# A graph layer and a mixture of experts on one core: direct column sums, a carried count row, row loads ahead of weights, and one expert's results on another engine

## The chip, the cores and the metric

One core of a Trainium2 chip. The metric is the time of one execution on the device, in microseconds; shorter is better. The engines are named as in the profile: PE (TensorE matmuls) and PEld (its weight loads), DVE (VectorE), ACT (ScalarE), POOL (GpSimd), and SP, which here only issues DMAs. Each engine works through its own instruction list in order and waits on semaphores.

## What is computed

The input is x, 3125 nodes of 256 features, and 50000 edges sorted by destination. All numbers are float32. Two layers with residuals:

```python
x = x + gnn(layernorm(x), edges)
x = x + ffn(layernorm(x))

def gnn(x):                                     # n = 3125, E = 50000
    dinv = rsqrt(1 + number of incoming edges)
    xw   = x @ conv_weight
    out  = segment_sum(dinv[row] * dinv[col] * xw[row], col) + conv_bias + x @ self_weight + bias
    mean, var = column mean and variance of out over all nodes
    return relu((out - mean) * rsqrt(var + 1e-5) * gamma + beta) + x

def ffn(x):                                     # 8 experts, capacity 489 rows each
    probs = softmax(x @ gate_w + gate_b)
    idx   = argmax(probs)                       # one expert for each row
    pos   = running count of rows of that expert
    y     = relu(rows @ w1[e] + b1[e]) @ w2[e] + b2[e]     # 256 -> 1024 -> 256
    return nan_to_num(y * probs[idx])           # rows beyond the capacity give 0
```

## The kernel before, in words

The rows lie in 25 tiles of 125 (`NT`, `NP`). Everything is one program with hand-written instruction lists for the five engines (`block.sync`, `block.gpsimd`, `block.scalar`, `block.tensor`, `block.vector`); the order of each list and the semaphores are all that sets the schedule. float32 matmuls are made of three products: an operand is split into a high part (`_hi`, a copy to fp32r on ACT) and a low part (`_lo`, a subtraction on DVE).

**First tiles (lines 394 to 420, 505 to 530, 600 to 700, 830 to 925, 1150 to 1300).** SP loads the edges and x in five groups of five tiles. DVE finds with PE's help where each chunk of 5 nodes has its edges (`past_b`, `in_b`, `less`, `first`), and POOL gathers those key spans (`kg`) once `first_ready` and the stored keys are there. The layer norm's statistics of group g are `norms(g)`; the root of the variance is ACT's `root(g)`. Tiles 0 to 4 are normed by ACT, the others by POOL. For each tile PE turns the normed rows (`turn_h`), ACT and DVE take the high and low part (`copy_hT`, `low_hT`), and PE multiplies by both weight matrices at once (`times_w`, 512 columns). In between, DVE splits the gathered keys into row, column and offset (`kw_bf`, `kr_bf`, `kv_bf`), PE turns them (after tiles `W_AT` and `RV_AT`), and after tile `DEG_AT` PE counts the edges of each node; ACT's root and DVE's reciprocal give `dinv`. Tiles before `DIRECT` park their product in `Y`, and are scaled by `dinv` later as messages (`high_messages` on ACT, `low_messages` on DVE); from tile `DIRECT` on the product goes from PSUM straight into the messages `YS`. Some parked tiles are taken in between (`OLD_HIGH`, `OLD_LOW`), the rest after tile 24. The one-hot tables that build the adjacency of tiles 0 and 1 are made at the places `ONEHOTS` lists; the adjacency of tile 0 is built in seven pieces from tile `BUILD_AT` on.

**Aggregation (lines 925 to 957, 690 to 712, 540 to 560, 1310 to 1350).** For each of the 25 destination tiles PE multiplies the adjacency (125 x 125 for each source tile) with the messages, 25 matmuls of 512 columns, with the next tile's adjacency built in between. DVE finishes the tile (`finish_tile`: two operations into `Y`, then `z_done`). For the batch norm it subtracts a shift three tiles behind (`deviate`, into `dev`, two buffers), ACT squares it (`square`), and POOL adds both to `acc` (`accumulate`), for tiles 0 to 22 (`BY_POOL` = 23). `deviate(t)` waits until POOL is done with tile t - 2.

**Column sums and batch norm (lines 966 to 997, 1410 to 1427).** After the aggregation PE turns the first two pairs (`turn_z`), then multiplies `acc`, the shift and the `dev` of tiles 23 and 24 by ones (`column_sums`), one output column each; every float32 matmul here is two passes in the trace. DVE and ACT make gains and lifts of it.

**Routing (lines 735 to 775, 1000 to 1075, 1428 to 1495).** The tiles are taken in 13 pairs; in turn i PE does `turn_back(i)`, `turn_z(i + 2)`, `logits(i - 2)`, `turn_h2(i - 1)`. Every two pairs form a group n (7 groups, the last has 3 tiles). At turn z + 1, where z is the pair behind the group, DVE picks each row's expert (`choose(n)`, ending with `pick`, line 1468) and PE counts (`count_tokens(n)`): a matmul of ones for every earlier tile (`add`, line 1049), one with an upper triangle (line 1059), and the adds inside the group. One turn later, at z + 2, DVE turns counts into slots (`place(n)`, lines 1477 to 1482). POOL then scatters the rows to `dispatched_rows` in HBM, one indirect DMA for each tile (line 585). SP has meanwhile written x to `out`.

**Experts (lines 425 to 470, 715 to 725, 775 to 822, 1078 to 1140, 1497 to 1570).** SP's list behind the sums is: weights of expert 0; x to `out`; weights of expert 1; wait for all scatters; rows (`R`) of experts 0 and 1, then their tails (the rest of a row: token, logits, residual). From expert 2 on the rows, weights and tail of an expert come as buffers are free. For each expert PE turns the rows (`turn_rows`, 8 transposes), ACT and DVE split them (`high_rows`, `low_rows`), and PE runs the hidden layer (8 steps of 6 matmuls, ACT's relu and copy, DVE's `low_hidden`) and the second layer (`add_hidden`). During the next expert's time ACT scales the four result blocks of 123 rows from PSUM (`take_result`, line 795), DVE makes them finite and adds the residual (`finish`, six operations, lines 1530 to 1537), and POOL scatters them to `out` (line 596). Expert 6's results are taken by ACT behind expert 7's hidden layer and finished on all four blocks at once; expert 7's are finished block by block.

## Time and profile before

| What | |
|---|---|
| Median of 3 runs | 577.13 us (576.3 to 577.18) |
| The profiled execution | 577.1 us, span 575.4 us, 8409 instructions |
| Mean granted TensorE clock | 0.900 of full speed |
| PE busy | 505.3 us, 88% of the span |
| DVE, ACT, POOL busy | 393.6, 304.3, 219.4 us (68%, 53%, 38%) |
| Aggregation matmuls (line 938) | 625, 158.8 us, 402 ns each |
| DMA | 50.75 MB, mean 88 GB/s |

The span runs from the first to the last instruction; the time outside it belongs to the launch. A busy share says how long an engine had something in hand, not that it set the end. Which wait sets the end is read in the chain of waits (followed back from the last instruction) and, stage by stage, in the timeline. In a row of the timeline the bracket gives the idle time of that engine ahead of the instruction and the instruction whose end closed it. Starts are us from the start of the span.

### The profile page before, as it was taken

How to read it: one execution, taken by the hardware profiler on the slowest of the kernel's cores; microseconds unless marked ns; L12 is line 12 of the kernel's file. 1: busy time of each engine (PE TensorE's matmuls, PEld its weight loads, DVE VectorE, ACT ScalarE, POOL GpSimd, SP SyncE). 2: the span in 40 equal slices, each digit the busy share in tenths (PEclk: the TensorE clock that was granted, in tenths of full speed). 3: DMA queues.
4: the chain of work that ended last, by engine and by line, in shares of the span. 5: the costliest groups of instructions: out<-in, count | busy, mean ns of one | idle time of the engine just before them, and what ended most of it. 6: DMA issues, size and time to landing. Idle time of an engine off the chain costs nothing.

```text
span 575.4 us, 8409 instructions
## 1 busy us (share of the span) xinstructions
PE 505.3 (88%) x3145; PEld 436.3 (76%) x3145; DVE 393.6 (68%) x646; ACT 304.3 (53%) x582; POOL 219.4 (38%) x164
## 2 busy tenths in 40 slices
PE   2688998999999999996999970799999999999980
PEld 2466776888888888885799960697989989899870
DVE  6598789998888888822554541244767867678683
ACT  2566773555555555542555430457585765957620
POOL 4678237764444444440034462000032150331525
PEclk9999999999999999997555555799999999999995
DMA  8600049200000000001437667520182562835201
GB/s 219 127 1 1 1 157 332 88 2 1 1 0 1 1 2 2 0 1 45 156 79 168 149 149 222 139 74 9 65 243 72 168 169 86 238 86 169 66 13 27
DMA packets 43297, 50.75 MB, mean 88 GB/s; under 512 B 11433, under 2 KB 34968, under 8 KB 43256
## 3 DMA queue, kind: packets, MB, share of 16 engines
q1 hardware_dynamic: 30536, 40.60, 24.5%
q0 software_dynamic: 12144, 9.08, 6.7%
q10 hardware_dynamic: 576, 0.52, 0.4%
q8 instruction: 25, 0.41, 0.3%
q14 instruction: 16, 0.13, 0.1%
HBM read 29.79 MB, written 22.23 MB: 90 GB/s over the span
## 4 chain that ended last, share of the span: by engine, by line
PE 71%; DVE 11%; issue 6%; ACT 5%; DMA 4%; POOL 2%; SPq 0%; POOLq 0%; DVEq 0%; ACTq 0%
PE PS L938 23%; PE PS L892 6%; PE PS L1111 4%; PE PS L1113 4%; PE PS L1112 4%; PE PS L1035 4%; PE PS L1097 4%; PE PS L1098 4%; PE PS L1099 4%; DMA R<-dispatched_rows 2%; PE PS L1007 2%; PE PS L1019 2%; PE PS L872 2%; PE PS L1049 2%; DVE OHR L1276 1%
## 5 line engine op out<-in xcount | busy, mean ns | idle before, releaser
L938 PE MATMUL PS<-YS,A 125*125 125x512 f32 x625 | 158.8, 402 | 3.3 <-DVE XY L1318 2.5
L662 ACT ACTIVATE A<-PS 125x500 fp32r<-125x500 f32 (+1 forms) x175 | 90.0, 597 | 83.4 <-PE PS L892 83.4
L938 PEld LDWEIGHTS PS<-YS,A 125*125 125x125 f32 x625 | 111.5, 186 | 28.1 <-issue 3.9
L596 POOL DMA_INDIRECT out<-yb,tok_i x32 | 51.0, 1593 | 170.1 <-issue 103.8
L1504 DVE TENSOR_TENSOR hid_lo<-hid,hid_hi 128x492 fp32r<-128x492 f32 x64 | 42.8, 668 | 52.3 <-ACT hid_hi L792 52.3
L787 ACT ACTIVATE hid<-PS,b1c 128x492 f32<-128x492 f32 x64 | 42.8, 669 | 57.8 <-PE PS L1099 50.8
L1111 PE MATMUL PS<-w_hi,hid_hi 128*123 128x256 f32 x256 | 73.1, 286 | 0.0
L1113 PE MATMUL PS<-w_hi,hid_lo 128*123 128x256 f32 x256 | 71.9, 281 | 0.0
L1112 PE MATMUL PS<-w_lo,hid_hi 128*123 128x256 f32 x256 | 71.8, 280 | 0.0
L548 POOL TENSOR_TENSOR acc<-acc,dev 125x512 f32<-125x512 f32 x23 | 35.4, 1538 | 82.0 <-ACT dev L699 82.0
L1276 DVE TENSOR_TENSOR OHV<-vT,lane_v 128x3150 bf16<-128x3150 bf16 x25 | 65.7, 2627 | 0.0
L1276 DVE TENSOR_TENSOR OHR<-rT,lane_r 128x3150 bf16<-128x3150 bf16 x25 | 47.7, 1907 | 16.3 <-PE PS L892 16.2
L1097 PE MATMUL PS<-buf_hi,w_hi 128*128 128x492 f32 x128 | 50.0, 391 | 3.2 <-issue 2.4
L892 PEld LDWEIGHTS PS<-OHV,OHR 128*125 128x125 bf16 x625 | 45.9, 138 | 8.9 <-DVE OHV L1276 0.4
L585 POOL DMA_INDIRECT dispatched_rows<-XY,slot_i x25 | 31.8, 1271 | 53.7 <-DVE slot_i L1482 48.2
L1098 PE MATMUL PS<-buf_lo,w_hi 128*128 128x492 f32 x128 | 49.8, 389 | 0.0
L1099 PE MATMUL PS<-buf_hi,w_lo 128*128 128x492 f32 x128 | 49.7, 389 | 0.0
L1111 PEld LDWEIGHTS PS<-w_hi,hid_hi 128*123 128x123 f32 x256 | 47.0, 184 | 1.6
L543 POOL TENSOR_TENSOR A<-A,ident 125x125 fp32r<-125x125 f32 x25 | 40.7, 1626 | 17.2 <-ACT A L662 17.2
L1112 PEld LDWEIGHTS PS<-w_lo,hid_hi 128*123 128x123 f32 x256 | 47.1, 184 | 0.0
L1113 PEld LDWEIGHTS PS<-w_hi,hid_lo 128*123 128x123 f32 x256 | 47.0, 184 | 0.0
L892 PE MATMUL PS<-OHV,OHR 128*125 128x125 bf16 x625 | 47.0, 221 | 0.0
(197 smaller groups left out, 891.8 us busy)
## 6 DMA issues: line engine op xcount, KB each, us to landing
raw<-in_L_ffn_w SPq DMA_DIRECT2D x16, 1024.0 KB, 7.3
dispatched_rows<-empty SPq DMA_DIRECT2D x8, 917.0 KB
tail<-dispatched_rows SPq DMA_DIRECT2D x8, 469.0 KB
R<-dispatched_rows SPq DMA_DIRECT2D x8, 448.0 KB
XY<-in_x SPq DMA_DIRECT2D x5, 560.0 KB
out<-XY SPq DMA_DIRECT2D x5, 448.0 KB
dispatched_rows<-empty SPq DMA_DIRECT2D x8, 90.1 KB
out<-yb,tok_i POOLq DMA_INDIRECT x32, 6.4
```

Of the source, the lines that this page charges most:

```text
L596: pool.indirect_dma_start(out=out, out_offset=bass.IndirectOffsetOnAxis(ap=tok_i[:, e % 2, j:j + 1], axis=0), in_=yb[:, e % 2, j, :], in_o ...
L662: act.activation(A[(t + 1) % 2][:, :, c[0] * CN:(c[0] + n) * CN].rearrange("p q (c w) -> p c q w", w=CN), PS[0:NP, count_bank(t, s), 0:n * ...
L787: act.activation(hid[:, f % 2], PS[:, 2 + f % 2, 0:SC], ACT.Relu, bias=b1c[:, one(KF * e + f)]).then_inc(hid_relu, 1)
L892: mm = pe.matmul(PS[0:NP, count_bank(t, s), i * NP:(i + 1) * NP], OHR[t % 2][:, c, 0:NP], OHV[t % 2][:, c, 0:NP], start=True, stop=True)
L938: mm = pe.matmul(o, A[(t + 1) % 2][:, q, :], YS[:, q].rearrange("p c d -> p (c d)"), start=(i == 0), stop=(i == NT - 1))
L1097: pe.matmul(PS[:, 2 + f % 2, 0:SC], h[:, k, cols], buf_hi[:, k], start=(k == 0), stop=False)
L1098: pe.matmul(PS[:, 2 + f % 2, 0:SC], h[:, k, cols], buf_lo[:, k], start=False, stop=False)
L1099: mm = pe.matmul(PS[:, 2 + f % 2, 0:SC], l[:, k, cols], buf_hi[:, k], start=False, stop=(k == KD - 1))
L1111: pe.matmul(o, hid_hi[:, f, cols], h[:, f], start=False, stop=False, skip_group_check=True)
L1112: pe.matmul(o, hid_hi[:, f, cols], l[:, f], start=False, stop=False, skip_group_check=True)
L1113: return pe.matmul(o, hid_lo[:, f, cols], h[:, f], start=False, stop=(f == KF - 1), skip_group_check=True)
L1276: return dve.tensor_tensor(oh[t % 2][:].rearrange("e c (l u) -> e c l u", u=2), numbers[:, t * CPT:(t + 1) * CPT, :].unsqueeze(2).to_broad ...
```

## The change

- First tiles: `norms(0)` moves ahead of the wait for the block counts, `wcs_lo` behind the first `nmr`. `DIRECT` goes from 13 to 15, the key split and its turns come two tiles later, the first build piece one tile later, the one-hot tables two tiles later, and three parked tiles instead of four are taken in between ahead of tile 24.
- Column sums: POOL accumulates tiles 0 to 21. Tiles 22, 23 and 24 get buffers of their own (`last_dev`), are subtracted without a wait for POOL, 22 and 23 ahead of the last tile's finish, and PE sums all three directly, the deviations before their squares.
- Counts: DVE keeps the picks of all groups so far as one row for each partition (`carry`, function `total`), and PE adds that row in place of all earlier tiles. `place(n)` moves into the turn of `choose(n)`, behind `layer_norms`.
- Loads: SP issues the weights of expert 1 behind the row loads of experts 0 and 1.
- Rows: transposes, high part, low part and the first hidden step go by the two halves of the 256 features.
- Expert 6: DVE instead of ACT takes the results from PSUM, block by block, two blocks inside expert 7's hidden layer and two behind it, each with its finish; the exponentials for it come ahead of expert 7's first hidden step.

```diff
-DIRECT = 13
-OLD_HIGH = {13: [0], 14: [1], 15: [2], 16: [3], 24: [4]}
-OLD_LOW = {15: [0], 16: [1], 17: [2], 22: [3], 24: [4]}
-ONEHOTS = {13: (0, 0), 14: (0, 1), 18: (1, 0), 20: (1, 1)}
+DIRECT = 15
+OLD_HIGH = {15: [0], 16: [1], 17: [2], 24: [3]}
+OLD_LOW = {17: [0], 18: [1], 19: [2], 24: [3]}
+ONEHOTS = {15: (0, 0), 16: (0, 1), 20: (1, 0), 22: (1, 1)}
-    BY_POOL = NT - 2
+    BY_POOL = NT - 3
-        return (2, 3)[t % 2] if t <= DIRECT else (4, 5, 2, 3)[(t - DIRECT - 1) % 4]
+        return (2, 3)[t % 2] if t <= DIRECT else (5, 4, 2, 3)[(t - DIRECT - 1) % 4]
+        last_dev = Part("oh", "oh").place("last_dev", [NP, NT - BY_POOL, 2, D])
+        def dev_of(t):
+            return dev[:, t % 2] if t < BY_POOL else last_dev[:, t - BY_POOL]
-        W_AT, RV_AT, DEG_AT, BUILD_AT = 4, 7, 12, 16
-        ROOTS = {2: 2, 7: 3, 12: 4}
+        W_AT, RV_AT, DEG_AT, BUILD_AT = 6, 9, 14, 17
+        ROOTS = {2: 2, 9: 3, 14: 4}
...
 # SP
-            weights(1)
             sp.wait_ge(scattered, 16 * NT)
             for b in range(2):
                 load_rows(b, b)
+            weights(1)
             for b in range(2):
                 load_tail(b, b)
...
 # ScalarE
             def high_rows(e):
-                act.wait_ge(r_turned, e + 1)
-                act.activation(buf_hi[:], PS[:, 0:KD, 0:SC], ACT.Copy).then_inc(buf_hi_ready, 1)
+                for k in range(KD):
+                    act.wait_ge(r_turned, KD * e + k + 1)
+                    act.activation(buf_hi[:, k], PS[:, k, 0:SC], ACT.Copy).then_inc(buf_hi_ready, 1)
-                    if e >= 1 and f == 2:
+                    if e >= 1 and f == (0 if e == NX - 1 else 2):
                         exponentials(e - 1)
-                if e >= 1:
+                if 1 <= e < NX - 1:
                     ready_to_take(e - 1)
...
 # TensorE
             for t in range(BY_POOL, NT):
+                pe.wait_ge(dev_ready, t + 1)
+                column_sums(dev_of(t), 0)
                 pe.wait_ge(squared, t + 1)
-                mm = column_sums(dev[:, t % 2], False)
+                mm = column_sums(dev_of(t), 1)
...
                 if n >= 1:
-                    pe.wait_ge(picked, n)
-                for t in range(t0):
-                    add(t, t0, start=(t == 0))
+                    pe.wait_ge(carried, n)
+                    add(carry[:, (n - 1) % 2], t0, start=True)
...
             def turn_rows(e):
-                for j in range(4):
-                    for k in range(KD):
+                for k in range(KD):
+                    for j in range(4):
                         mm = pe.transpose(...)
-                mm.then_inc(r_turned, 1)
+                    mm.then_inc(r_turned, 1)
             def hidden(e):
-                pe.wait_ge(buf_hi_ready, e + 1)
-                pe.wait_ge(buf_lo_ready, e + 1)
...
                     for k in range(KD):
+                        if f == 0:
+                            pe.wait_ge(buf_hi_ready, KD * e + k + 1)
+                            pe.wait_ge(buf_lo_ready, KD * e + k + 1)
...
 # VectorE
             link(dve.tensor_scalar(pack_base[:], pack_base[:], float(MIDR), None, ALU.add))
+            norms(0)
             dve.wait_ge(blocks_summed, 1)
...
-            dve.wait_ge(wcs_hi_ready, 1)
-            dve.tensor_tensor(wcs_lo[:], wcs[:], wcs_hi[:].bitcast(F32), ALU.subtract).then_inc(wcs_lo_ready, 1)
-            norms(0)
             link(layer_rstd(0, std_ready))
...
+            dve.wait_ge(wcs_hi_ready, 1)
+            dve.tensor_tensor(wcs_lo[:], wcs[:], wcs_hi[:].bitcast(F32), ALU.subtract).then_inc(wcs_lo_ready, 1)
             norms(1)
...
             rstd_of(2)
+            low_hT(4)
+            low_hT(5)
             dve.wait_ge(spans_gathered, 16 * CG)
...
-                if t >= 2:
+                if 2 <= t < BY_POOL:
                     dve.wait_ge(acc_done, t)
...
+            for t in range(NT - LAG, NT - 1):
+                deviate(t)
             finish_tile(NT - 1)
-            for t in range(NT - LAG, NT):
-                deviate(t)
+            deviate(NT - 1)
...
+            def total(n):
+                if n + 1 == len(ROUTES):
+                    return
+                t0, t1 = ROUTES[n]
+                dve.wait_ge(picked, n + 1)
+                picks = pick[:, t0:t1].rearrange("p t e -> p e t")
+                if n == 0:
+                    link(dve.tensor_reduce(taken[:], picks, AX_X, ALU.add))
+                    dve.tensor_copy(carry[:, 0], taken[:]).then_inc(carried, 1)
+                else:
+                    link(dve.tensor_reduce(taken[:], picks, AX_X, ALU.add))
+                    dve.wait_ge(carried, n)
+                    dve.tensor_tensor(carry[:, n % 2], taken[:], carry[:, (n - 1) % 2], ALU.add).then_inc(carried, 1)
...
-            for i in range(NU + 3):
+            for i in range(NU + 2):
                 if i < NU:
                     residual(i)
-                for n, (a, z) in enumerate(GROUP_PAIRS):
-                    if i == z + 2:
-                        place(n)
-                    if i == z + 1:
-                        choose(n)
+                groups = [n for n, (a, z) in enumerate(GROUP_PAIRS) if i == z + 1]
+                for n in groups:
+                    choose(n)
                 if i < NU:
                     layer_norms(i)
+                for n in groups:
+                    place(n)
+                    total(n)
...
+            e = NX - 1
+            for f in range(KF):
+                low_hidden(e, f)
+                if f == 0:
+                    probabilities(e - 1)
+                    tokens(e - 1)
+                    dve.wait_ge(probs_ready, e)
+                    dve.wait_ge(ffn_done, 4 * e)
+                elif f == KF // 2 - 1:
+                    low_part(e, 1)
+                elif f in (1, 5):
+                    take_result(e - 1, f // 4)
+                    beyond(e - 1, f // 4, f // 4 + 1)
+                elif f in (2, 6):
+                    finite(e - 1, f // 4, f // 4 + 1)
+            for j in range(2, 4):
+                take_result(e - 1, j)
+                beyond(e - 1, j, j + 1)
+                finite(e - 1, j, j + 1)
+            probabilities(e)
+            tokens(e)
             for j in range(4):
-                finish(NX - 1, j, j + 1)
+                finish(e, j, j + 1)
```

## Rows read from the trace of the kernel before

**Rows 1.** The chain of waits, shares of the span by engine.

```profile
PE 71%; DVE 11%; issue 6%; ACT 5%; DMA 4%; POOL 2%; SPq 0%; POOLq 0%; DVEq 0%; ACTq 0%
```

**Rows 2.** Timeline of the first tiles: start, duration, engine, line, instruction, idle before.

```profile
16.30 1.28 ACT L617 ACT_TABLE_LOAD   x1 [5.18 <-DVE mv L1158]
...
49.83 0.48 PE L868 MATMUL PS<-wcs_hi,hT_hi 128*125 128x512 f32 x1
...
74.03 3.70 ACT L648 ACTIVATE YS<-XY,dinv 125x256 fp32r<-125x256 f32 x9
...
92.58 1.85 PE L938 MATMUL PS<-YS,A 125*125 125x512 f32 x7 [2.46 <-DVE XY L1318]
```

**Rows 3.** Timeline of the column sums; then stretches: busy times, PEclk, DMA share, GB/s.

```profile
261.03 1.02 PE L976 MATMUL PS<-ident,XY 125*128 125x125 f32 x8
...
264.39 0.42 DVE L1325 TENSOR_TENSOR dev<-XY,shift 125x256 f32<-125x256 f32 x1 [1.49 <-POOL acc L548]
264.41 1.07 PEld L982 LDWEIGHTS PS<-ones,acc 125*128 125x128 f32 x8 [2.60 <-POOL acc L548]
...
266.43 3.49 PEld L982 LDWEIGHTS PS<-ones,dev 125*128 125x128 f32 x16
...
264.00:266.00 2.00, 1.59 (x11) 1.58 (x11) 0.42 (x1) 0.42 (x1) 0.35 (x1) 0.81 0.00 0
266.00:268.00 2.00, 2.00 (x11) 1.98 (x10) 0.00 (x0) 0.00 (x0) 0.00 (x0) 0.50 0.01 4
```

**Rows 4.** Timeline of groups 3 and 6 of the count; one piece of the chain.

```profile
313.47 0.19 DVE L1468 TENSOR_TENSOR pick<-lg,v 125x32 bf16<-125x32 f32 x1
...
314.29 0.27 PE L1059 MATMUL PS<-pick,upper 125*125 125x32 bf16 x1
...
339.13 2.36 PE PS L1049 x22
...
340.03 0.18 DVE L1468 TENSOR_TENSOR pick<-lg,v 125x24 bf16<-125x24 f32 x1
...
341.33 0.26 PE L1059 MATMUL PS<-pick,upper 125*125 125x24 bf16 x1
```

**Rows 5.** From the last scatter to expert 0: timeline, chain, and the gathers' landing.

```profile
345.08 2.60 SPq L432 DMA_DIRECT2D raw<-in_L_ffn_w  x2
...
348.58 7.01 DMA dispatched_rows<-XY,slot_i
...
DMA to landing us min/median/max: 4.7/5.6/7.2
...
360.29 1.90 PE L1081 MATMUL PS<-ident,R 123*128 123x123 f32 x8 [18.50 <-DMA R<-dispatched_rows]
362.29 0.99 ACT L778 ACTIVATE buf_hi<-PS 128x984 fp32r<-128x984 f32 x1 [20.63 <-PE PS L1081]
363.31 1.18 DVE L1499 TENSOR_TENSOR buf_lo<-PS,buf_hi 128x984 fp32r<-128x984 f32 x1 [16.10 <-ACT buf_hi L778]
```

**Rows 6.** Timeline of the tail, from expert 7's first hidden step.

```profile
537.14 0.67 DVE L1504 TENSOR_TENSOR hid_lo<-hid,hid_hi 128x492 fp32r<-128x492 f32 x1 [1.52 <-ACT hid_hi L792]
...
541.76 2.28 DVE L1451 TENSOR_TENSOR w_lo<-raw,w_hi 128x2048 fp32r<-128x2048 f32 x1
...
547.15 1.55 ACT L795 ACTIVATE yb<-PS,prb 123x256 f32<-123x256 f32 x4
547.28 0.67 DVE L1504 TENSOR_TENSOR hid_lo<-hid,hid_hi 128x492 fp32r<-128x492 f32 x1 [0.54 <-ACT hid_hi L792]
...
556.36 0.29 DVE L1530 TENSOR_SCALAR fin_a<-yb 123x256 f32<-123x256 f32 x1 [0.54 <-ACT yb L795]
...
559.55 0.70 DVE L1532 TENSOR_SCALAR fin_b<-fin_b 123x256 f32<-123x256 f32 x1
...
566.66 0.42 DVE L1537 TENSOR_TENSOR yb<-fin_b,tail 123x256 f32<-123x256 f32 x1
...
569.45 1.41 POOL L596 DMA_INDIRECT out<-yb,tok_i  x1 [0.30 <-issue]
```

More of the change, by code:

```diff
@@ L202, in gnn_then_moe @@
         pick = p.place("pick", [NP, NT, NX], BF16)
+        carry = p.place("carry", [NP, 2, NX], BF16)
+        taken = p.place("taken", [NP, NX])
         e8 = p.place("e8", [SP4, 2, 4, NX])
@@ L322, in gnn_then_moe @@
                              "logits_done"))
[L323 to L324 removed]
+        picked, carried, counted, slots_ready, scattered = (
+            sem(s) for s in ("picked", "carried", "counted", "slots_ready", "scattered"))
         raw_ld = [sem(f"raw_ld{half}") for half in range(2)]
@@ L977, in turn_z, with column_sums @@
                 mm.then_inc(z_turned, 1)
-            def column_sums(source, first):
-                for c in range(2):
-                    for k in range(KD):
-                        mm = pe.matmul(PS[:, S_BANK, c * KD + k:c * KD + k + 1], source[:, c, k * 128:(k + 1) * 128],
-                                       ones[:, 0:1], start=(first and c + k == 0), stop=False, skip_group_check=True)
+            def column_sums(source, c, first=False):
+                for k in range(KD):
+                    mm = pe.matmul(PS[:, S_BANK, c * KD + k:c * KD + k + 1], source[:, c, k * 128:(k + 1) * 128],
+                                   ones[:, 0:1], start=(first and k == 0), stop=False, skip_group_check=True)
                 return mm
@@ L1045, in counts, with add @@
                     return PS[0:NP, bank, (t - t0) * NX:(t1 - t0) * NX].rearrange("p (t e) -> p t e", e=NX)
-                def add(t, after, start=False, stop=False):
-                    return pe.matmul(counts(after), ones_bf[0:NP],
-                                     pick[:, t].unsqueeze(1).to_broadcast([NP, t1 - after, NX]),
+                def add(row, after, start=False, stop=False):
+                    return pe.matmul(counts(after), ones_bf[0:NP], row.unsqueeze(1).to_broadcast([NP, t1 - after, NX]),
                                      start=start, stop=stop, skip_group_check=True)
@@ L1060, in count_tokens @@
                 for t in range(t0, t1 - 1):
-                    mm = add(t, t + 1, stop=(t == t1 - 2))
+                    mm = add(pick[:, t], t + 1, stop=(t == t1 - 2))
                 mm.then_inc(counted, 1)
```

62 lines of the change are left out of this document (34 added, 28 removed).

## The prediction

> **What bounds the kernel now.** I read the chain of waits first, then the timeline stage by stage, the granted clock over the column sums, and the delivery times of the POOL queue. The chain lies on TensorE for 71% of the span [rows 1]: the aggregation and the experts keep it full, and nothing in the diff touches their matmuls. What can move the end lies in the seams: the first tiles, the column sums, the routing, the step from dispatch to expert 0, and the tail. Stretches are serial, so what one seam saves arrives at the end, except where said. The sum is made against the profiled execution, 577.1 us (span 575.4, 1.7 around it); the median, 577.13, is the same.
>
> **The change, part by part.**
>
> *First tiles.* The statistics of x group 0 now run on VectorE (DVE) while it waits for the block counts, and wcs_lo follows behind them. ScalarE sat idle for 5.18 us before its table load at 16.30 [rows 2]; the load can start up to that much earlier, and tile 0 with it. This does not carry through: the degree root hangs on the gathered key spans, which follow the same first_ready as before, so I leave dinv where it is, just after tile 13's start at 49.83. What is won is that TensorE is two tiles further by then (DIRECT 13 to 15). From 49.83, 12 tiles last until ScalarE's burst at 74.03, 2.0 us each; some 0.4 of it are waits for the one-hot tables and build matmuls, which only shift to later tiles, so a tile is worth 1.6 and two give 3.2. Given back: two more tiles are staged as old messages and one fewer is taken inline, so the burst grows from 9 to 12 at 0.41 (3.70 / 9), 1.2 us on ScalarE and on VectorE behind it. VectorE releases TensorE at 92.58 (2.46 idle there), so this counts. The last count copy now comes behind the last tile's copies, some 0.3. Net **1.7**. Moving the key split from tile 4 to 6 is free as long as tile 6 waits no longer than tile 4 did. Upper bound 3.3 (burst hidden); lower, a loss of 1, if x group 0 lands so late that it holds first_ready and the gathers.
>
> *Column sums.* Now deviations 22 to 24 queue behind the last tile, and number 24 waits 1.49 for POOL's accumulation [rows 3]. TensorE, done with turn_z at 262.05, starts the sums only at 264.41. After the change 22 and 23 are subtracted before the last tile and nothing waits for POOL, so the sums start at about 262.05; tile 24's deviation follows the aggregation directly on an idle VectorE and is read last, so I cost it at nothing. There are 8 more matmul passes, 36 for 28. Eight passes took 1.07 at the upper clock, 0.134 each; sixteen took 3.49 at granted clock 0.50 (1.2 GHz), 0.218 each. The clock's mean of 0.81 in 264 to 266 puts the fall near 265.25. If it falls there again, 24 passes fit before it and 12 follow at 0.218: end 267.9, against 269.9 now. **2.1** saved (with rounding). Bounds: all at the lower clock 0.1, all at the upper 3.1. The middle is taken since the fall comes some 3 us after dense work ended, and that moment does not move.
>
> *Counts.* Group n re-adds every earlier tile's picks: 2, 6, 10, 14, 18 and 22 matmuls; 22 of them take 2.36, 0.107 each [rows 4]. One carry row replaces them. Only what runs past the pick counts. Group 3's pick ends at 313.66, its upper-triangle matmul starts at 314.29: with 0.06 for the signal, 0.57 saved. Groups 4 and 5 add four matmuls each, 0.43: 1.00 and 1.43. Group 6's pick ends at 340.21 and its matmul starts at 341.33: 1.06. Groups 1 and 2 give nothing. Sum **4.1**. VectorE pays: place(n) comes one turn earlier, before the next residual, and total(n) adds two small operations of 0.19, some 0.45 with their signals; TensorE is turning the next pair back meanwhile, so I cost it at nothing. If that cover is gone, VectorE pays about 0.3 in each of six groups: lower bound 2. Upper 4.1, as all carry work beyond the picks is then gone. POOL's scatters start earlier too, since place does, so they do not take the path over.
>
> *Rows before weights.* SP issues expert 1's weights at 345.08 [rows 5], and the last scatter takes 7.01 to land. Now the weights go behind the row loads. Quiet gathers of the same queue land in 5.6, but with rows a quarter as long; I take half the difference, **0.7** (bounds 2.3, from 4.7, and -0.2, from 7.2). SP's queue behind: the weights land some 10 us after the rows, and expert 1's conversion comes only after expert 0's hidden stage, about 13 us of matmuls from there; the tails are wanted later still. That costs nothing unless they come much later.
>
> *Rows turned by halves.* Eight transposes take 1.90, the copy 0.99 and the subtraction 1.18, in series [rows 5]. By halves the first matmul waits for 0.95, 0.57 and 0.65; the second half follows beside three matmuls. Saved **1.9** at expert 0 only; for the others the turn lies under the second layer. The halved operations add a fixed 0.1 each on ScalarE and VectorE, which idle there. Bounds 1.5 and 2.0.
>
> *Expert 6 on VectorE.* Now ScalarE's four copies wait behind expert 7's hidden stage (547.15, 1.55 in all), VectorE finishes them until 556.36, and expert 7's four pieces of six operations run 556.36 to 567.08, 2.68 each; POOL's last scatter starts at 569.45 [rows 6]. Afterwards expert 6 also takes four pieces of 2.68 and four copies on VectorE at about 0.4: 12.4. Two of them, 6.2, go into the hidden stage, 537.14 to 547.95, where eight subtractions of 0.67, one of 2.28 and some 0.5 for probabilities leave 2.7 free. So the stage ends 3.5 late, expert 6 ends at 547.95 + 3.5 + 6.2 = 557.65 and expert 7, 0.6 later, takes 10.7: 569.0, and POOL follows at 569.05. **0.4** saved. TensorE's last result comes at about 562, before VectorE asks. Bounds: 2.0 (pieces without POOL beside them) and -2.0 (each slowed by half a microsecond more).
>
> Sum 1.7 + 2.1 + 4.1 + 0.7 + 1.9 + 0.4 = 10.9; 577.1 - 10.9 = **566.2**.
>
> **Rivals.** *Front and tail give nothing.* TensorE's lead ends in the wait for the key split at tile 6, and VectorE, denser in the tail, ends 1.5 later than now. For it: VectorE ends both stretches already. Against: dinv no longer finds TensorE on tile 13. 566.2 + 1.7 + 1.9 = 569.8.
>
> *The clock stays up.* With the pause of 2.4 us before the sums gone, it might not fall, and the routing, from 269.9 to 341.33 at 0.50 now, would run at up to 0.134 / 0.218 of its length: (71.4 - 4.1) x 0.385 = 26 less at most, 540. Against: the batch-norm step still leaves TensorE idle for some 3 us behind the sums. The Trainium skill, "TensorE: Matmul & The Clock Gate", section "HAM oscillation — how this bites in real kernels", holds that idle gaps between bursts let the clock fall, and that keeping matmuls gapless holds it; by that alone the sums would end at their upper bound.
>
> *Slower: VectorE stands still beside POOL's scatters.* From 537 on it has no slack left, and 12 scatters (experts 5, 6, 7) of 1.41 run beside it. If each held it for as long, it would end at 558.25 + 4 x (2.68 - 0.4) + 12 x 1.41 = 584.3, and the kernel at 577.1 - 10.5 + (584.3 - 569.45) = 581.4; 10.5 is what the other parts save. From about 1 us per scatter the other parts' gain is eaten up. The trace speaks against it: the one-input operation at 559.55 took 0.70 where its like take 0.29, so a scatter costs about 0.4, which is in the 2.68. The Trainium skill, "SBUF — State Buffer", section "Who interferes with whom", says that the port pair of the two engines is an exclusive lock and the later one blocks fully; that is this rival, and the 0.4 does not bear it out in full.
>
> *The new load order does nothing:* the scatter lands in 7.0 on its own, 566.9; this lies inside the forecast.
>
> **How the numbers follow.** Forecast, with its unknown prices: 0.75. Front and tail nothing: 0.16. Clock up: 0.03. Slower: 0.04. Unseen: 0.02, counted as no change. The measurement tells about 0.2%, 1.2 us, from nothing. Faster 0.94, same 0.02, slower 0.04. The bounds of all terms together would reach from 561 to about 574; not all go one way, and with 569.8 inside, 561.5 to 572 leaves out the clock, the slower case and the ends.
>
> **What would show it.** Right: sums done about 4 us earlier (front and sums), the carry line down to a few matmuls with the upper-triangle matmul 0.06 after the pick, the first expert matmul about 2.3 after the rows land instead of 4.2, the last scatter landing under 6.5. The release at 92.58 should come near 90.9. Wrong: a wait of TensorE on VectorE after place(n), rows landing no earlier although the slots are ready earlier, expert 7's second layer waiting so long on hid_lo that ScalarE's last copies fall behind VectorE, or 1.2 GHz missing from the routing.

## The result, and the profile after

Four runs of the changed kernel took 551.13, 554.67, 563.93 and 564.76, median 559.3; the ratio to the kernel before, of the runs compared, is 0.9593 [0.9528, 0.9659]. That is faster, as forecast, and outside the range. The four belong to two groups, which are called upper and lower here by their mean granted clock. The ratio sets the two upper runs beside four of the kernel before that are all lower, so it holds the clock as well as the change. In the profiled one of the first two, TensorE's clock came back to 2.4 GHz in the routing (mean granted clock of the two 0.943 and 0.938); by their mean (0.905, 0.901) it did not, or not for long, in the last two. Over all runs made for this study the changed kernel has 8 of 16 in the upper group (550.3 to 554.7, median 551.5) and 8 in the lower (562.6 to 564.9, median 564.0). The kernel before has the same two groups, which the runs known at the forecast did not show: 14 of 60 at 561.1 to 567.1 (median 562.7, clock 0.932 to 0.937) and 46 at 573.4 to 578.8 (median 577.3, clock 0.895 to 0.909). Like with like, the change saves 13.3 in the lower group and 11.3 in the upper; the forecast of 566.2 was for the lower.

The profiled execution took 551.13 (span 549.4), one of the upper group. Its chain of waits, shares of the span:

```profile
PE 62%; DVE 11%; ACT 5%; issue 3%; DMA 3%; POOL 1%; SPq 0%; POOLq 0%; DVEq 0%; ACTq 0%
```

TensorE's share was 71% [rows 1], but the two chains don't cover the same: this one can be followed back only to the aggregation's start at 70.33 (its shares add up to 85%), and in the kernel before 29 us of TensorE lie ahead of that point. Behind it, the stretch in which TensorE's part of the chain fell is the routing, from 61.4 to 23.7 us. Stretches of the routing (length, busy time of PE, PEld, DVE, ACT, POOL; granted clock; DMA share, GB/s):

```profile
262.00:264.00 2.00, 2.00 (x19) 2.00 (x19) 0.00 (x0) 0.00 (x0) 0.00 (x0) 1.00 0.01 4
264.00:266.00 2.00, 0.92 (x8) 0.84 (x7) 0.55 (x4) 0.30 (x1) 0.00 (x0) 0.65 0.00 0
266.00:268.00 2.00, 0.05 (x1) 0.09 (x1) 0.65 (x4) 1.21 (x3) 0.00 (x0) 0.50 0.70 250
268.00:270.00 2.00, 1.97 (x8) 1.60 (x9) 0.80 (x2) 0.70 (x2) 0.00 (x0) 0.50 1.02 392
270.00:272.00 2.00, 1.79 (x8) 1.57 (x8) 1.57 (x7) 1.03 (x3) 0.00 (x0) 0.64 1.08 368
272.00:274.00 2.00, 0.81 (x7) 0.81 (x8) 1.53 (x7) 1.56 (x5) 0.00 (x0) 1.00 0.50 167
...
280.00:300.00 20.00, 16.85 (x138) 14.76 (x136) 16.50 (x77) 15.88 (x36) 11.63 (x11) 1.00 0.67 162
...
302.00:310.00 8.00, 7.20 (x36) 6.55 (x35) 5.53 (x28) 5.04 (x12) 5.22 (x6) 0.51 0.89 193
```

The clock falls at about 264.6 (0.65 of the two us from 264), near where it fell before [rows 3], but comes back at about 271.4 and stays until 302. Before, it stayed at 0.50 until 367. From the first relu to the last slots took 53.2; before, 70.9.

The front (timeline: start, duration, engine, line, instruction, idle before):

```profile
11.62 1.28 ACT L625 ACT_TABLE_LOAD   x1 [1.10 <-DVE mv L1168]
...
54.96 0.44 PE L901 MATMUL PS<-OHV,OHR 128*125 128x125 bf16 x4 [1.37 <-DVE OHV L1288]
...
70.33 3.54 PE L947 MATMUL PS<-YS,A 125*125 125x512 f32 x8 [1.41 <-ACT A L670]
...
89.67 2.60 PE L947 MATMUL PS<-YS,A 125*125 125x512 f32 x7 [2.19 <-DVE XY L1330]
```

The same eight matmuls at the start of the aggregation, before:

```profile
74.24 2.10 PE L938 MATMUL PS<-YS,A 125*125 125x512 f32 x8 [0.89 <-issue]
```

The table load is 4.7 earlier than at 16.30 and the release 2.9 earlier than at 92.58 [rows 2]. But TensorE waits for the second one-hot table of tile 0 at 54.96 and once more ahead of the aggregation, whose first eight matmuls take 3.54, not 2.10: the granted clock is 0.51 in 70 to 72, and again in 92 to 94. The aggregation ends 1.3 earlier, not 2.9.

Column sums, and the chain's piece of them (start, duration):

```profile
259.73 1.02 PE L985 MATMUL PS<-ident,XY 125*128 125x125 f32 x8
260.58 0.95 PE L990 MATMUL PS<-ones,acc 125*128 125x1 f32 x8
...
261.99 2.93 PE L990 MATMUL PS<-ones,last_dev 125*128 125x1 f32 x24
```

No pause is left: 24 passes take 2.93, 0.122 each, all but the last few (from 264.6 on) at the upper level, against 3.49 for 16 [rows 3]. The matmul behind the pick now follows it closely in groups 3, 5 and 6 of the count, as in the last one here (in group 4, where the clock had just fallen, by 0.33):

```profile
318.31 0.18 DVE L1481 TENSOR_TENSOR pick<-lg,v 125x24 bf16<-125x24 f32 x1
...
318.55 0.18 PEld L1068 LDWEIGHTS PS<-pick,upper 125*125 125x125 bf16 x1 [1.12 <-DVE pick L1481]
318.55 0.28 PE L1068 MATMUL PS<-pick,upper 125*125 125x24 bf16 x1 [1.02 <-DVE pick L1481]
```

TensorE waits for the pick and follows 0.06 behind its end, as the prediction asked; before, it came 1.12 behind [rows 4]. From the last scatter to expert 0, a piece of the chain and then the timeline:

```profile
325.77 5.19 DMA dispatched_rows<-XY,slot_i
```

```profile
330.98 3.02 SPq L445 DMA_DIRECT2D R<-dispatched_rows  x4
334.10 0.94 SPq L440 DMA_DIRECT2D raw<-in_L_ffn_w  x2
...
335.70 1.90 PE L1090 MATMUL PS<-ident,R 123*128 123x123 f32 x8 [16.66 <-DMA R<-dispatched_rows]
336.88 0.58 ACT L787 ACTIVATE buf_hi<-PS 128x492 fp32r<-128x492 f32 x1 [16.93 <-PE PS L1090]
337.49 1.43 DVE L1528 TENSOR_TENSOR buf_lo<-PS,buf_hi 128x492 fp32r<-128x492 f32 x2 [13.09 <-ACT buf_hi L787]
...
338.31 0.75 PE L1107 MATMUL PS<-buf_hi,w_hi 128*128 128x492 f32 x1 [0.71 <-ACT buf_hi L787]
```

The last scatter lands in 5.19, not 7.01 [rows 5], and the first expert matmul comes 2.61 behind the first turn of rows, not 4.31. The tail:

```profile
517.54 2.29 DVE L1464 TENSOR_TENSOR w_lo<-raw,w_hi 128x2048 fp32r<-128x2048 f32 x1
...
520.91 0.48 DVE L1555 TENSOR_SCALAR yb<-PS,prb 123x256 f32<-123x256 f32 x1
...
532.43 0.32 DVE L1561 TENSOR_SCALAR fin_a<-yb 123x256 f32<-123x256 f32 x1 [0.54 <-ACT yb L804]
...
542.09 0.42 DVE L1571 TENSOR_TENSOR yb<-fin_b,tail 123x256 f32<-123x256 f32 x1
...
543.44 1.40 POOL L604 DMA_INDIRECT out<-yb,tok_i  x1 [0.98 <-DVE yb L1571]
```

From the first expert matmul to the last scatter it is 205.13; before, 204.85 (569.45 [rows 6] less 364.60).

### The profile page after: what moved, and what is told of

Same layout as the page of the kernel before. It is cut to its first block, busy times and chain, and to the rows that moved or that the text cites. A ratio compares the mean times of both kernels' runs of the same rounds, so it can differ in the third digit from the quotient of the medians.

```text
span 549.4 us, 8352 instructions
## 1 busy us (share of the span) xinstructions
PE 484.6 (88%) x3087; PEld 413.3 (75%) x3087; DVE 400.6 (73%) x688; ACT 303.6 (55%) x588; POOL 217.7 (40%) x163
## 4 chain that ended last, share of the span: by engine, by line
PE 62%; DVE 11%; ACT 5%; issue 3%; DMA 3%; POOL 1%; SPq 0%; POOLq 0%; DVEq 0%; ACTq 0%
PE PS L947 25%; PE PS L901 6%; PE PS L1121 4%; PE PS L1123 4%; PE PS L1122 4%; PE PS L1107 4%; PE PS L1108 4%; PE PS L1109 4%; DMA R<-dispatched_rows 2%; PE PS L1090 1%; PE PS L1030 1%; ACT rT L746 1%; PE PS L1046 1%; DVE w_lo L1464 1%; ACT XY L758 1%
## 5 line engine op out<-in xcount | busy, mean ns | idle before, releaser
L947 PE MATMUL PS<-YS,A 125*125 125x512 f32 x625 | 161.5, 407 | 3.6 <-DVE XY L1330 2.2
L947 PEld LDWEIGHTS PS<-YS,A 125*125 125x125 f32 x625 | 113.3, 189 | 29.1 <-issue 2.3
L556 POOL TENSOR_TENSOR acc<-acc,dev 125x512 f32<-125x512 f32 x22 | 30.3, 1378 | 79.0 <-ACT dev L707 79.0
L551 POOL TENSOR_TENSOR A<-A,ident 125x125 fp32r<-125x125 f32 x25 | 44.6, 1785 | 19.9 <-ACT A L670 19.9
```

Of the source, the lines that this page charges most:

```text
L551: pool.tensor_tensor(own, own.bitcast(F32), ident[0:NP, 0:NP], ALU.add).then_inc(own_added, 1)
L947: mm = pe.matmul(o, A[(t + 1) % 2][:, q, :], YS[:, q].rearrange("p c d -> p (c d)"), start=(i == 0), stop=(i == NT - 1))
```

## The experiments

Theory 1 throughout: the parts save about the size forecast, and what comes on top is the clock in the routing, which comes back in some runs of either kernel. The rivals stand in each expectation. In the lists of times the two groups are told apart by the mean granted clock. The runs come from five chips; beside them, the median of the kernel before's lower group is 576.7 to 577.6.

### The changed kernel again

> The changed kernel once more, nothing edited, to see how its runs are spread. Theory 1 (the parts save about what was forecast, some 12, and what came on top is TensorE's clock, which came back early in the routing): the times fall into two groups, near 564 with a mean granted clock near 0.90 and near 551 to 555 with 0.94, and nothing between. Theory 2 (one of the parts simply saves 10 to 13 more than forecast, the clock is a bystander): one group, spread by no more than the 2 us of the kernel before.

> The changed kernel once more beside it on the same chip, for how often its runs fall into the one group and the other. If the change itself makes the return likelier than in the kernel before (8 runs of 47 so far, against 5 of 10): again about half. If the two kernels are alike: 1 run of 6, or none.

No edit. Measured: 551.3, 551.6, 551.9 and 562.6, 564.0, 564.9 in again, 550.3, 550.7, 551.7 and 562.8, 564.0, 564.1 in again_b; nothing between. The kernel before took 561.8 to 562.7 in four of 11 runs beside again, and about 563 in five of 12 beside again_b, with one more at 567.1 at the same clock. So theory 2 falls, and the kernel before has the upper group too; the ratio of the shorter runs of both, beside again, is 0.9808 [0.9789, 0.9827]. The profile of again is one of the lower group:

```profile
272.00:274.00 2.00, 1.03 (x5) 0.64 (x4) 1.64 (x5) 2.00 (x5) 0.00 (x0) 0.72 1.05 347
274.00:276.00 2.00, 1.81 (x15) 1.63 (x15) 1.30 (x6) 1.55 (x5) 0.00 (x0) 1.00 0.01 3
276.00:278.00 2.00, 1.68 (x11) 1.59 (x12) 1.76 (x10) 1.52 (x4) 0.00 (x0) 0.63 0.54 143
...
280.00:300.00 20.00, 19.54 (x95) 18.24 (x93) 11.93 (x53) 12.00 (x27) 7.26 (x6) 0.50 0.44 111
```

Here the clock came back as well, at about 273, but fell at 276.5 and stayed down. Its stretches against those of the kernel before, both at the lower level in nearly all of the routing, give what the parts are worth; they stand in the table below, behind the prediction's steps. Whether the change makes the return likelier stays open: 8 of 16 against 14 of 60, but on the chip of again_b half against half.

### One part undone at a time

> The column sums as before, everything else as changed. Theory 1: about 4 more in the stretch from the aggregation's end to the sums' end, so runs near 568 at the low clock; where the clock comes back in the routing near 557; both can occur. Theory 3 (the pause of TensorE ahead of the sums is what kept the clock down in the kernel before, and closing it is what brings it back): no run has the clock back in the routing, all near 568 or above.

```diff
-    BY_POOL = NT - 3
+    BY_POOL = NT - 2
...
-            for t in range(NT - LAG, NT - 1):
-                deviate(t)
             finish_tile(NT - 1)
-            deviate(NT - 1)
+            for t in range(NT - LAG, NT):
+                deviate(t)
```

(with the old buffers and waits). Measured: 566.7 to 568.7 in five runs, 554.3 in one. The pause is back:

```profile
264.54 1.05 PE L990 MATMUL PS<-ones,acc 125*128 125x1 f32 x8 [2.37 <-POOL acc L556]
```

The lower group is 3.2 longer (567.2 against 564.0), the one upper run 2.8; theory 3 falls by that run.

> Counts and places as before, everything else as changed. Theory 1: the clock rises, where it does, some 3 us into the turns behind the batch norm, ahead of the first count, so both groups occur again; the low one near 568 (4.1 more), the high one near 553 to 556, since re-adding earlier picks takes half as long at the upper level. Theory 4 (the carried row is what lets the clock rise, by freeing TensorE's queue): no run has it back, all near 568.

```diff
-                if n >= 1:
-                    pe.wait_ge(carried, n)
-                    add(carry[:, (n - 1) % 2], t0, start=True)
+                for t in range(t0):
+                    add(pick[:, t], t0, start=(t == 0))
```

(and `place` one turn later, no `total`). Measured: 566.2 to 568.6 in five, 553.3 in one; theory 4 falls by that one. Against 564.0 and 551.5 this is 4.1 and 1.8. In its profile the 22 matmuls end 1.3 behind the pick:

```profile
335.16 2.50 PE L1060 MATMUL PS<-pick,ones_bf 125*125 125x24 bf16 x22
...
336.20 0.18 DVE L1482 TENSOR_TENSOR pick<-lg,v 125x24 bf16<-125x24 f32 x1
...
337.50 0.26 PE L1069 MATMUL PS<-pick,upper 125*125 125x24 bf16 x1
```

The first relu to the last slots takes 70.94, to the hundredth what the kernel before takes; in undo_sums, undo_loads, undo_tail and undo_halves, where the clock stays at 0.50 from there to the slots, it is 66.78 or 66.79.

> Expert 1's weights ahead of the wait for the scatters again, everything else as changed. Theory 1: the weights' transfer on the same DMA engines is what held the last scatter up, so from its start to the issue of the rows it is 7.0 again instead of 3.8 to 5.2, and runs stand near 567 at the low clock and near 554 at the upper. Rival (the forecast): a scatter lands in some 6 to 7 with or without the weights, 0.7 between them, near 564.6.

```diff
+            weights(1)
             sp.wait_ge(scattered, 16 * NT)
             for b in range(2):
                 load_rows(b, b)
-            weights(1)
```

Measured: 566.3, 568.2, 568.9, and one at 561.5 with clock 0.932. That one is 7.5 above the 554 of theory 1 for the upper level, and no profile explains it. The chain, the queue that issues the weights, and the chain of again:

```profile
340.56 7.14 DMA dispatched_rows<-XY,slot_i
```

```profile
337.07 2.60 SPq L440 DMA_DIRECT2D raw<-in_L_ffn_w  x2
```

```profile
338.39 4.02 DMA dispatched_rows<-XY,slot_i
```

7.14 to land with the weights ahead, 3.8 to 4.1 without in every other profile of the lower group with the changed order. So 3.0 to 3.3 for the order alone, and the rival is out.

> Rows of an expert turned, copied and subtracted whole again, everything else as changed. Forecast and theory 1: from the first turn of rows to the first expert matmul 4.3 again instead of 2.6, and nothing at the other experts: 1.7 to 1.9 more, 565.7 at the low clock. Rival: the other seven experts' turns show too (first expert matmul to last scatter 206 or more instead of 205.0), 567 or more.

```diff
-                for k in range(KD):
-                    for j in range(4):
+                for j in range(4):
+                    for k in range(KD):
                         mm = pe.transpose(PS[:, k, j * SP4:(j + 1) * SP4], R[:, e % 2, j, k * 128:(k + 1) * 128],
                                           ident[0:SP4, 0:SP4])
-                    mm.then_inc(r_turned, 1)
+                mm.then_inc(r_turned, 1)
```

The copy and the subtraction, and their waits, follow in the same way. Measured: 565.6, 565.6, 566.0 and 554.6, 554.9, 556.4; from the turn (348.71) to the first matmul (353.06) 4.35, against 2.61. The rest is 205.20, about as with halves (205.0 to 205.1). The lower group is 1.6 longer (565.6 against 564.0), about the forecast; the upper is 3.4 longer (554.9 against 551.5), twice the forecast, and no profile of such a run exists.

> Expert 6's results taken by ScalarE and finished in one piece again, everything else as changed. Theory 1: expert 7's hidden stage loses its waits (the first expert matmul to the last one 195 to 196 instead of 197.5), and VectorE's work behind it grows back (last matmul to last scatter 10.8 instead of 7.55): 0.5 to 1 longer in all, 564.6 at the low clock. Rival: the pieces on VectorE cost as much in the hidden stage as they save behind it, no difference within 0.5.

```diff
-                if 1 <= e < NX - 1:
+                if e >= 1:
                     ready_to_take(e - 1)
...
-            for e in range(NX - 1):
+            for e in range(NX):
                 for f in range(KF):
                     low_hidden(e, f)
```

with expert 7's own loop of VectorE, and its `take_result` pieces, taken out, and the exponentials back at step 2. Measured: 561.5, 563.7, 563.9 and 552.9: no difference in the lower group (median 563.7), 1.4 by one run in the upper. The last matmul and the last scatter:

```profile
544.90 0.28 PE L1123 MATMUL PS<-w_hi,hid_lo 128*123 128x256 f32 x1
```

```profile
555.98 1.41 POOL L604 DMA_INDIRECT out<-yb,tok_i  x1 [0.30 <-issue]
```

The matmuls end 193.7 behind the first one (196.9 to 197.6 in the three profiles of the changed kernel), the scatter starts 10.8 behind them (7.6 there). Sum 204.5 against 204.5 to 205.1: theory 1's half to one us is not there, and the rival stands.

> The first tiles, the order of the messages and VectorE's first norms as before, everything else as changed. Theory 1: the release of TensorE comes some 2 to 2.9 later (92.6 to 93.5), but the granted clock does not fall at the start of the aggregation or falls less often, so that the aggregation's end comes only 0.2 to 1.3 later (261.2 to 262): net of the clock the new front is worth about 1. Rival (the forecast): 1.7 at the aggregation's end.

```diff
-DIRECT = 15
+DIRECT = 13
...
-    W_AT, RV_AT, DEG_AT, BUILD_AT = 6, 9, 14, 17
+    W_AT, RV_AT, DEG_AT, BUILD_AT = 4, 7, 12, 16
```

with the tables that go with them, and `norms(0)` and `wcs_lo` in their old places. Measured: 553.1, 555.4, 563.2, 565.9. The aggregation ends at 261.57; in the eleven profiles in which the changed front stands as it is, at 259.8 to 261.3, median 260.4. Its release, and its clock:

```profile
91.36 2.68 PE L947 MATMUL PS<-YS,A 125*125 125x512 f32 x7 [2.49 <-DVE XY L1328]
```

```profile
70.00:72.00 2.00, 2.00 (x9) 1.13 (x7) 1.36 (x4) 1.35 (x5) 0.00 (x0) 1.00 0.00 0
...
92.00:94.00 2.00, 2.00 (x8) 1.46 (x7) 2.00 (x2) 0.00 (x0) 1.43 (x1) 0.53 1.00 328
```

No fall at 70 here; the eleven all fall between 70 and 74, and each of them near 55 or at 92 as well. So about 1.2 net by this one profile, inside theory 1's bounds, but not by its steps: the release comes at 91.36, not at 92.6 or later, hardly behind the eleven (89.7 to 91.9, median 91.1), and the clock falls at 92. The same old front has its release at 92.58 in the kernel before: it differs from run to run by as much as the gain to be read.

### Keeping TensorE at work

All of these add matmuls of 512 bf16 columns against the identity, into a bank that is unused at that point; their results are never read. No run tells what it is in these matmuls that counts, their width or the work as such.

> The changed kernel, and TensorE given 12 matmuls of 512 columns without use behind the column sums and 5 ahead of the first turn of h2, into a PSUM bank that nothing uses then, to leave it no pause around the batch norm. Theory 1: the clock does not fall at the sums, every run has the upper level until late in the routing, all near 549 to 551, one group. If the clock falls whatever TensorE does there: two groups as without, each up to 2 later.

```diff
+            def fill(n):
+                for _ in range(n):
+                    pe.matmul(PS[:, CT_BANKS[1], 0:512].rearrange("p (a b) -> p a b", b=128), ident_bf[:],
+                              ident_bf[:].unsqueeze(1).to_broadcast([128, 4, 128]), start=True, stop=True,
+                              skip_group_check=True)
...
             mm.then_inc(sums_done, 1)
+            fill(12)
...
+                if i == 1:
+                    fill(5)
                 if 1 <= i <= NU:
                     turn_h2(i - 1)
```

Measured: 551.8 to 553.8 in three runs, 560.8 to 562.0 in three. Two groups, against theory 1; and the fall came all the same:

```profile
262.00:264.00 2.00, 2.00 (x19) 1.97 (x18) 0.42 (x1) 0.42 (x1) 0.00 (x0) 1.00 0.00 0
264.00:266.00 2.00, 2.00 (x18) 1.84 (x19) 0.01 (x1) 0.00 (x0) 0.00 (x0) 0.97 0.05 12
266.00:270.00 4.00, 4.00 (x12) 1.59 (x11) 1.18 (x8) 2.21 (x5) 0.00 (x0) 0.59 0.74 243
...
280.00:300.00 20.00, 19.55 (x94) 18.39 (x95) 12.76 (x56) 12.05 (x27) 7.77 (x7) 0.50 0.47 118
```

TensorE had no pause from the aggregation to 270 by the busy times, and the clock fell at 265.9, behind some 5 us of turns and one-column matmuls. It came back at 269.3, while the added ones ran, and fell once more at 279.6. Its return alone does not keep it.

> The changed kernel, and only the 2 matmuls without use ahead of each later turn of h2 (none behind the sums, none ahead of the first turn, none in the dispatch). If the return behind the batch norm decides: two groups, the long one no better than 564, since on a TensorE at the lower level the 24 matmuls cost up to 0.43 each. If it comes back now and then in any run and what follows decides whether it stays: one group near 551 to 555.

```diff
-                pe.wait_ge(h2_ready, t1)
                 if u >= 1:
                     pe.wait_ge(h2T_ready, u)
+                fill(H2_BANK, 0 if u == 0 else 2)
+                pe.wait_ge(h2_ready, t1)
```

Measured: 549.4, 549.6, 551.1 and 557.8, 558.3, 559.0 (clock 0.930 to 0.934). Between the two expectations: still two groups, but the longer one is 5 to 6 below the 564 that the first of them had as its least, with a mean clock between those of the two groups (0.90 and 0.94). So in those runs it was up for a part of the routing more; which, isn't known, as the profile is one of the short runs.

> The changed kernel, and TensorE given 512-column matmuls without use: 12 behind the column sums, 5 ahead of the first turn of h2 and 2 ahead of each later one, 52 behind the last counts and 14 when the last scatter has landed. Theory 1: wide matmuls, not busy time, hold the clock up; it may fall at the sums but comes back during the 12 and stays through the routing and into expert 0: one group of runs, 543 to 548 (551.5 less the routing's last 17 us at half clock, some 4, and expert 0's start, some 2). Rival: the clock falls in the routing as without, and the added matmuls then cost 0.43 each on a full TensorE, 26 of them in the routing: 564 to 572.

The two edits above together (12, 5, 2 each), and in the dispatch:

```diff
+            fill(X2_BANK, 52)
+            pe.wait_ge(scattered, 16 * NT)
+            fill(X2_BANK, 14)
             turn_rows(0)
```

Measured: one group, 549.2 to 554.1, median 550.15, ratio 0.9547 [0.9517, 0.9578]. The clock is 1.00 from 270.4 to 311 in the profile, which is the longest of the six:

```profile
280.00:300.00 20.00, 18.67 (x148) 15.09 (x147) 16.54 (x76) 15.61 (x37) 11.52 (x10) 1.00 0.58 141
```

With both edits all six runs have the upper level through most of the routing (it falls at 311.4 in the profile); the rival is out. The median is 2 above the forecast's 548.

> The kernel before, with the same matmuls without use as in fill_route (12 behind the column sums, 5 and 2 ahead of the turns of h2, 52 and 14 in the dispatch). Theory 1 (the clock in the routing is a thing apart from the change): the clock comes back behind the sums in every run, one group near 561 to 564, where the few short runs of the kernel before lie (561.8 to 562.7); fill_route's 550.2 is then 11 to 13 below it at the same clock, near the forecast's 10.9. Rival (the change makes the upper level possible): no gain or a loss from the added matmuls, 575 to 585.

The same matmuls in the kernel before. Measured: 560.9 to 566.1, median 562.6, one group, where the kernel before has its 14 short runs. So the clock is a thing apart, and near the same clock (0.956 to 0.968) the change is worth 12.5 (562.6 less 550.15, on two chips).

> fill_route, with expert 6's results back on ScalarE, and more matmuls without use where TensorE waits in the front: 6 ahead of the first one-hot tables, 6 ahead of the aggregation, 9 ahead of its third tile. Theory 1: the granted clock stays at 1.00 through the front, so that the aggregation ends near 258 instead of 259.8 to 261, and the tail gives back 0.5: 546 to 548, one group. Rival: the clock falls there all the same, or the fills delay the first tile by more than they give: 550 to 552.

```diff
+                if t == BUILD_AT:
+                    fill(R_BANK, 6)
                 if 0 <= t - BUILD_AT < SEGS:
...
+                            if t == 2:
+                                fill(G_BANK, 9)
                             pe.wait_ge(z_done, t - 1)
...
+            fill(H_BANKS[0], 6)
             aggregate(0)
```

(on top of fill_route and undo_tail.) Measured: 545.6 to 553.9, median 548.06: the fastest median of the study, faster than both kernels in every run but two that lie within the upper group of the changed one. The spread is wider than theory 1 had it, and overlaps that of fill_route. The front keeps its clock, and the aggregation ends at 258.09:

```profile
70.00:72.00 2.00, 1.64 (x7) 1.02 (x7) 1.92 (x6) 2.00 (x7) 0.69 (x1) 1.00 0.01 4
...
90.00:92.00 2.00, 2.00 (x16) 1.68 (x15) 2.00 (x2) 0.43 (x1) 1.59 (x1) 1.00 0.97 333
```

What spreads the runs may be the landing of the last scatter, by this piece of the chain:

```profile
323.83 9.36 DMA dispatched_rows<-XY,slot_i
```

> best, without the 52 and 14 matmuls in the dispatch. Open is why the last scatter of best took 9.4 to land (7 to 3.8 elsewhere) with a DMA share of 0.06 to 0.14 in the last 4 us. Theory A (at the upper clock the routing hands scatters and stores of x out faster than they are moved, and what is left over ends late): the landing stays at 7 or more, and without warm matmuls expert 0 starts at the lower level, some 2 to 3 later: 549 to 551. Theory B (the matmuls in the dispatch delay it): the landing is back at 5.2 or less, 544 to 547 in spite of expert 0's start.

The 52 and 14 matmuls taken out. Measured: 547.4 to 554.6, median 551.9; in its profile, the shortest run, the scatter lands in 4.18. The one profile speaks for theory B, the median for theory A. The other profiles at the upper level lean to B: fill_route, with the matmuls in the dispatch, lands in 8.0, and after, again_b and hold, without them, in 5.2, 6.1 and 4.7. Why stays open.

## Why the prediction was wrong

**The step that failed** is the rival "the clock stays up", with its chance of 0.03, and under it the premise of the whole sum: that 1.2 GHz through the routing belongs to this kernel. It belongs to some of its runs. "The batch-norm step still leaves TensorE idle for some 3 us behind the sums" was right as to the pause (3.02), and the clock did fall, though 0.3 ahead of that pause; that it could come back within the routing, behind the first turns, was not looked at. "1.2 GHz missing from the routing" was named as the sign of being wrong, and it is the one that came. The chance was wrong: half the runs, and 14 of 60 of the kernel before, in which nothing was changed. The price was wrong too: "26 less at most" took TensorE as the bound of the whole routing at either level. In the profiled run the routing gave 17.7, of which 4.2 are the counts at the lower level, so the clock 13.6. At the upper level TensorE waits for ScalarE, 0.84 in every second pair of tiles from 280 to 300 and 0.2 to 0.3 in the others:

```profile
296.65 0.65 PE L1030 MATMUL PS<-ident,XY 125*128 125x125 f32 x4 [0.84 <-ACT XY L758]
```

and the clock fell again at 302, so that, with the start, 22 of the 53 us ran at the lower level. The Trainium skill, "TensorE: Matmul & The Clock Gate", section "HAM oscillation — how this bites in real kernels", on which that rival leaned, puts the fall down to idle gaps; the trace does not agree, since the clock fell at 264.6, ahead of the gap, with TensorE busy 2.00 of the 2 us before 264 (and in fill_bn it fell with no gap at all). The same page, section "What's actually happening", says that one kernel can differ from run to run by the moment at which its work falls; the two groups would fit that, and no run here tests it. What the traces show is where the fall lies. In the eight profiles with the changed sums and no added matmuls, it came 3.6 to 4.3 behind the end of the aggregation in four, and there the clock did not come back in the routing (undo_loads, undo_tail, undo_counts, undo_halves). It came 4.7 and 4.9 behind it in the two in which the clock came back and stayed (after, again_b), and 4.6 and 5.3 in the two in which it came back and fell again within 7 us (undo_front, again). That is a regularity of eight profiles, not a cause shown: what sets the place of the fall stays open.

By steps, at the lower clock (profile of again against that of before; sums add up to the 14.67 between their last scatters at 554.78 and 569.45):

| step | predicted (bounds) | measured | by |
|---|---|---|---|
| first tiles | 1.7 (-1 to 3.3) | 0.2; median 0.8 over eleven profiles; 3.1 in best | end of the aggregation, 261.19 before |
| column sums | 2.1 (0.1 to 3.1) | 3.9 | aggregation's end to sums' end 8.81, then 4.94 |
| counts | 4.1 (2 to 4.1) | 4.16; 6.1 in this profile, 3.4 us of it at the upper clock | 70.94, then 66.78; 64.83 |
| rows before weights | 0.7 (-0.2 to 2.3) | 3.0 | scatter to row loads 7.02, then 4.03 |
| rows by halves | 1.9 (1.5 to 2.0) | 1.7 | 4.31, then 2.61 |
| expert 6 | 0.4 (-2 to 2.0) | -0.2 | 204.85, then 205.01 |

- *First tiles*: the release comes earlier, as forecast: at 90.81, 89.97 and 89.67 in the three profiles of the changed kernel, 1.8 to 2.9 before the old 92.58. One premise did not hold. The prediction left `dinv` where it was, and it came 2.1 earlier (before, then after; 1.2 of it in undo_front too, with the old front):

```profile
50.15 0.32 DVE L1258 RECIPROCAL dinv<-sqdeg 125x25 f32<-125x25 f32 x1 [0.28 <-ACT sqdeg L689]
```

```profile
48.05 0.32 DVE L1270 RECIPROCAL dinv<-sqdeg 125x25 f32<-125x25 f32 x1 [0.28 <-ACT sqdeg L697]
```

And "a loss" came from a place not named: the one-hot tables of tile 0 are made at 15 and 16 and used from 17 on (13, 14 and 16 before), one tile less in between, so TensorE waits 1.37 for the second; it stands idle 1.41 ahead of the aggregation, and starts that at half clock. Kept at work, the same front gives 3.1 in best and 2.7 in best_quiet, close to the upper bound.
- *Column sums*: the prediction's own sum gives 2.0, not 2.1. The mis-sized term is "If it falls there again, 24 passes fit before it": the fall does not keep its place. In this profile it came 5.3 behind the end of the aggregation instead of 4.0, behind the last pass; in undo_loads and undo_tail it came 3.6 behind it, and the sums took 6.0 and 6.1. So 2.7 to 3.9. The upper bound of 3.1 was too low as well: at the upper level the 36 passes take 4.25, 0.118 each, not 0.134.
- *Counts*: right to a tenth, and so was the cover of VectorE's extra work.
- *Rows before weights*: the term was half the way from 7.0 down to 5.6, which was the landing of gathers of other shapes; the true price was that of the scatter alone, 3.8 to 4.1, which no row of before showed; the weights' 2 MB were the whole delay. At the upper clock 0.9 and 1.8 of it are left in the two profiles of the changed kernel, as the landing is 6.1 and 5.2 there.
- *Halves*: right.
- *Expert 6*: "the stage ends 3.5 late" is what the trace shows (last `hid_lo` 186.9 behind the first expert matmul, before 183.4), and expert 7's pieces took 10.1 for the forecast's 10.7; but expert 0 now has 5.3 of its us at half clock where it had 3.0, about 1.1 more, and undoing the part costs nothing. VectorE does not stand still beside the scatters: the rival "slower" is out.

So of the 2.1 forecast for front and tail the lower group has at most 0.8, which is nearer to the rival "Front and tail give nothing" than to the forecast; the sums and the loads gave more than forecast. Had the median been the lower group's 564.0, it would have lain 2.2 under the forecast, inside the range, in part because these misses cancel.

## What to carry to other kernels

Before costing a stretch at the clock that one profile shows, look at the mean granted clock of every run: four runs can all fall into the commoner of two groups. Where the engine that bounds a stretch may run at either of two clocks, cost the stretch twice, with the next engine's bound at the upper one, and give the second case the share of runs that has it. An edit that frees another engine can take work from TensorE at a seam; the pause it leaves is paid at half clock in the stretch behind it, and matmuls without use in that pause may be worth more than the edit.

## What the runs showed of the hardware

That the busy share of TensorE says little about its clock: before, 2.00 busy us of 2 stand beside 0.50 [rows 3] as well as, here, beside 1.00, and the clock fell in a stretch without a pause (fill_bn, 265.9). That the clock came back while TensorE did nothing but turns (from 267.95 to 271.4 in the changed kernel). That the last scatter lands in 3.8 to 4.1 in all seven profiles of the lower group with the weights behind the rows, and in 4.2 to 9.4 in the six of the upper; why is not shown, and in best the DMA share is only 0.04 to 0.14 for the last four us of the landing. And that a scatter's issue on POOL can take longer beside the `w_lo` subtraction on VectorE: two of the last three scatters take 2.07 and 1.90 beside it instead of 1.19 (in the kernel before 2.37 and 1.90), while the subtraction takes 2.28, as it does elsewhere.
